# A graph layer and expert layer on one core: another order in the setup of the aggregation

**Profile.** How to read it: one execution, slowest core, us unless ns; L and a number is a source line. 1 busy time by engine, 2 the same in 40 slices (tenths; PEclk the granted TensorE clock), 3 DMA queues, 4 the chain that set the end, 5 groups by cost and what they waited for, 6 DMA issues and landing times. The chain is left out here.

```text
span 453.6 us, 8279 instructions
## 1 busy us (share of the span) xinstructions
PE 356.4 (79%) x2649; PEld 229.6 (51%) x2649; DVE 308.8 (68%) x707; ACT 245.5 (54%) x458; POOL 98.9 (22%) x116
## 2 busy tenths in 40 slices
PE   0015895999999999999985999994677868999820
PEld 0004563666666666666542555552445443777610
DVE  4799898767676767585103899996589551688830
ACT  1145784656556565565203987861687500888710
POOL 6750062000000000000002000001004664177770
PEclk9999997999999999999996999999599888999965
DMA  6999930000000000000007123000001223456410
GB/s 214 281 155 283 271 84 1 0 2 0 1 0 1 0 1 0 1 1 0 0 1 199 41 48 90 7 2 2 2 1 58 83 91 117 135 152 179 132 50 6
DMA packets 34126, 30.60 MB, mean 67 GB/s; under 512 B 12212, under 2 KB 30833, under 8 KB 34080
## 3 DMA queue, kind: packets, MB, share of 16 engines
q1 hardware_dynamic: 30516, 21.94, 19.1%
q0 software_dynamic: 3568, 8.13, 5.4%
HBM read 14.98 MB, written 16.66 MB: 70 GB/s over the span
## 5 line engine op out<-in xcount | busy, mean ns | idle before, releaser
L282 PE MATMUL h_ps<-at,xhl 128*128 (+1 forms) x800 | 150.8, 339 | 0.1
L321 ACT ACTIVATE at<-build_ps 128x500 f32 (+1 forms) x160 | 103.8, 730 | 64.3 <-PE build_ps L275 63.8
L282 PEld LDWEIGHTS h_ps<-at,xhl 128*128 (+1 forms) x800 | 76.1, 99 | 49.8 <-issue 3.6
L245 DVE TENSOR_TENSOR zoh<-iota,z 128x1008 f16<-128x1008 f16 x80 | 56.7, 709 | 46.2 <-PE build_ps L275 45.7
L275 PE MATMUL build_ps<-zoh,soh 128*128 128x126 f16 x640 | 54.3, 232 | 13.0 <-DVE soh L245 11.6
L275 PEld LDWEIGHTS build_ps<-zoh,soh 128*128 128x128 f16 x640 | 45.6, 104 | 25.7 <-DVE soh L245 11.5
L245 DVE TENSOR_TENSOR soh<-iota,slo 128x1024 f16<-128x1024 f16 x80 | 57.2, 715 | 0.0
L1301 POOL DMA_INDIRECT out_dram<-yT,hT x36 | 38.1, 1057 | 24.5 <-DVE yT L1721 16.3
L888 PE MATMUL up_ps<-hs,w1s 128*128 128x400 f16 x192 | 35.5, 345 | 6.9 <-DVE hs L965 6.9
L816 POOL MEMSET esum<- 128x9 f32 x1 | 0.1, 107 | 166.0 <-issue 166.0
L1290 POOL DMA_INDIRECT by_expert<-xt,row x25 | 25.3, 1012 | 40.1 <-DVE row L1654 33.7
(11 more groups left out here) (221 smaller groups left out, 534.4 us busy)
## 6 DMA issues: line engine op xcount, KB each, us to landing
by_expert<-nobody SPq DMA_DIRECT2D x2, 4144.0 KB, 25.8
hT<-by_expert SPq DMA_DIRECT2D x16, 259.0 KB, 3.6
xt<-in_x_dram SPq DMA_DIRECT2D x4, 640.0 KB, 5.0
xs<-in_L_ffn_W_dram SPq DMA_DIRECT2D x4, 512.0 KB
w<-in_L_gnn_W_dram SPq DMA_DIRECT2D x2, 512.0 KB, 7.4
out_dram<-yT,hT POOLq DMA_INDIRECT x36, 2.6
hT<-by_expert SPq DMA_DIRECT2D x4, 129.5 KB
xt<-in_x_dram SPq DMA_DIRECT2D x1, 512.0 KB
```

What stands on the lines that cost most here:

```text
L245: dve.tensor_tensor(to[:, u].rearrange("p b (i two) -> p b i two", two=2), iota16[:, 0:n].rearrange("p (i two) -> p i two", two=2).unsquee ...
L282: last = pe_.matmul(self.h_ps[:, g % 2, k, 0:GN], xhl[:, bass.ds(t, 1), part, k * P:(k + 1) * P].rearrange("p a b -> p (a b)"), self.at[:, ...
L321: act_.activation(to.rearrange("p t (b r) -> p b t r", r=W), fr.rearrange("p b (t r) -> p b t r", r=W), ACT.Copy).then_inc(self.s_at, 1)
```

**Old kernel.**

| | before |
|---|---|
| median of 3 runs | 453.07 us |
| profiled execution, its own time | 455.27 us |
| its span in the profile | 453.6 us |
| TensorE matmuls busy | 356.4 us (79%) |
| VectorE busy | 308.8 us (68%) |
| ScalarE busy | 245.5 us (54%) |
| GpSimd busy | 98.9 us (22%) |

**Computes.**

```python
# x (3125, 256); src, dst (50000,), sorted by dst
def gnn(node_feats, src, dst, eps, W1, b1, W2, b2, gamma, beta):
    neigh = segment_sum(node_feats[src], dst, num_segments=3125)
    h = (1.0 + eps) * node_feats + neigh
    h = relu(h @ W1 + b1) @ W2 + b2
    return batch_norm(h) * gamma + beta
x = x + gnn(layernorm(x), src, dst, ...)
x = x + ffn(layernorm(x), ...)        # each node goes to one of 32 experts
```

**Modification.** VectorE takes the statistics in two parts (10 tiles, then 15), and the second part stands between the steps of group 0. Edge chunk 0 is gathered and unpacked ahead of the other chunks; chunks 1 to 4 are turned and copied after steps 3, 5, 6 and 8 of group 0. Three of the five parts of x are normalised on ScalarE. The low part of x, which GpSimd subtracted, is subtracted on VectorE (`low`). The first batch of the nodes' own term is turned in group 0. ScalarE copies a build step with one instruction instead of two, for which the products lie 128 columns apart instead of 126. The unpack of chunks 2 to 4 comes after group 2 instead of ahead of it. The semaphores of the setup are cleared on GpSimd at the start of the dense layers.

```diff
             def build(self, pe, step, u, wait):
                 pe.wait_ge(self.s_oh, 2 * step + 2)
                 if wait:
-                    pe.wait_ge(self.s_at, 2 * step - 2)
+                    pe.wait_ge(self.s_at, step - 1)
                 for b in range(BPS):
-                    last = pe_.matmul(self.build_ps[:, u, b // QUAD, (b % QUAD) * ZP:(b % QUAD + 1) * ZP],
+                    last = pe_.matmul(self.build_ps[:, u, b // QUAD, (b % QUAD) * P:(b % QUAD) * P + ZP],
...
             def keep(self, act, g, i, u):
-                for q in range(2):
-                    to = self.at[:, g % 2, :, bass.ds((2 * i + u) * BPS * W + q * QUAD * W, QUAD * W)]
-                    fr = self.build_ps[:, u, q, 0:QUAD * ZP].rearrange("p (b z) -> p b z", z=ZP)[:, :, 0:Z]
-                    act_.activation(to.rearrange("p t (b r) -> p b t r", r=W),
-                                    fr.rearrange("p b (t r) -> p b t r", r=W), ACT.Copy).then_inc(self.s_at, 1)
+                to = self.at[:, g % 2, :, bass.ds((2 * i + u) * BPS * W, BPS * W)]
+                fr = self.build_ps[:, u].rearrange("p q (b z) -> p (q b) z", z=P)[:, :, 0:Z]
+                act_.activation(to.rearrange("p t (b r) -> p b t r", r=W),
+                                fr.rearrange("p b (t r) -> p b t r", r=W), ACT.Copy).then_inc(self.s_at, 1)
...
+            TA = 2 * XT
+            ROW_AT = {3: 1, 5: 2, 6: 3, 8: 4}
+            SELF_AT = {7: 0, STEPS + 1: 1, STEPS + 3: 2, STEPS + 5: 3, STEPS + 6: 4, STEPS + 7: 5, STEPS + 8: 6}
...
             # GpSimd
-                for c in range(BC):
+                def gather_line(c):
                     pool_.indirect_dma_start(
                         lines[:, c, :], None, dl, bass.IndirectOffsetOnAxis(ap=linei[:, c:c + 1], axis=0)
                     ).then_inc(s_lines[c], 16)
+                for c in range(3):
+                    gather_line(c)
...
+                pool.wait_ge(s_idx, 1)
+                gather_row(pool, 0, s_rows[0])
+                for c in range(3, BC):
+                    gather_line(c)
-                for c in range(BC):
+                for c in range(1, BC):
                     pool.wait_ge(s_idx, c + 1)
                     gather_row(pool, c, s_rows[c])
...
-                for i in range(XG):
-                    pool.wait_ge(s_hi, i + 1)
-                    t, n = i * XT, XT
-                    pool_.tensor_tensor(xhl[:, t:t + n, 1, :], xs[:, t:t + n, :], xhl[:, t:t + n, 0, :],
-                                        ALU.subtract).then_inc(s_lo, 1)
...
             # TensorE
-                for c in range(BC):
-                    pe.wait_ge(s_rowsf, c + 1)
-                    turn_row(c, turned_ps).then_inc(s_turned, 1)
-                one.tensor_group(pe, 0)
+                turn(0)
+                for step in range(STEPS):
+                    one.build(pe, step, step % 2, step >= 2)
+                    if step in ROW_AT:
+                        turn(ROW_AT[step])
+                    if step in SELF_AT:
+                        turn_self_when_ready(pe, SELF_AT[step])
...
             # ScalarE
+                def normalise(g):
+                    act.wait_ge(s_rstd, 1 if g < 2 else 2)
+                    for t in range(g * XT, (g + 1) * XT):
+                        act_.activation(xs[:, t, :], xt[:, t, 0:D], ACT.Identity, bias=nmr[:, t:t + 1],
+                                        scale=rstd[:, t:t + 1]).then_inc(s_xs[g], 1)
...
+                root_of(0)
                 keep_row(0)
-                act.wait_ge(s_var, 1)
-                act_.activation(root[:], var[:], ACT.Sqrt).then_inc(s_root, 1)
-                keep_row(1)
-                for g in range(EARLY):
-                    split(g)
-                for c in range(2, BC):
-                    keep_row(c)
-                one.scalar_group(act, 0)
-                act.wait_ge(s_selfw, 1)
+                split(0)
+                for step in range(STEPS):
+                    one.keep(act, 0, step // 2, step % 2)
+                    if step in ROW_AT:
+                        keep_row(ROW_AT[step])
+                    if step in SELF_AT:
+                        act.wait_ge(s_selfw, 1)
+                        keep_self(act, SELF_AT[step], selfT, s_selfT, s_self)
+                    if step == 2:
+                        normalise(1)
+                    if step == 4:
+                        split(1)
+                    if step == 6:
+                        root_of(1)
+                    if step == 8:
+                        normalise(2)
+                split(2)
                 for step in range(STEPS):
                     one.keep(act, 1, step // 2, step % 2)
-                    if step % 2 == 1 and step // 2 + EARLY < XG:
-                        split(step // 2 + EARLY)
+                    if step == 0:
+                        normalise(3)
+                        split(3)
+                    if step == 4:
+                        split(4)
...
             # VectorE
+                group_stats(0)
+                count(0)
+                group_stats(1)
+                variance(0)
+                count(1)
+                inverse(0)
+                layernorm(0)
+                count(2)
                 vec.wait_ge(s_turnedk, 2)
                 unpack_rows(link, 0, 1)
-                vec.wait_ge(s_late, 3)
-                one.vector_group(vec, 0)
+                vec.wait_ge(s_late, 2)
+                for step in range(STEPS):
+                    one.onehots(vec, step, step % 2, step >= 2)
+                    if step == 0:
+                        group_stats(2)
+                        count(3)
+                    if step == 1:
+                        count(4)
+                    if step == 2:
+                        group_stats(3)
+                    if step == 3:
+                        group_stats(4)
...
+                    if step == 4:
+                        variance(1)
+                    if step == 6:
+                        inverse(1)
+                    if step == 7:
+                        low(0)
+                    if step == 9:
+                        low(1)
+                for step in range(STEPS):
+                    if (STEPS + step) * BPS == P:
+                        vec.wait_ge(s_turnedk, 4)
+                        unpack_rows(link, 1, 2)
+                    one.onehots(vec, STEPS + step, step % 2, True)
+                    if step == 0:
+                        low(2)
+                    if step == 1:
+                        layernorm(4)
+                    if step == 3:
+                        low(3)
+                    if step == 5:
+                        low(4)
+                one.vector_group(vec, 2, s_self)
                 vec.wait_ge(s_turnedk, 2 * BC)
-                unpack_rows(link, unpacked, BC)
+                unpack_rows(link, 2, BC)
```

More of the change, by code:

```diff
@@ L91, in gnn_moe_kernel @@
     XT = T // XG
-    assert NP == T * P and D == 2 * P and EPART * EK == E and T % XG == 0 and QUAD * ZP <= 512
+    assert NP == T * P and D == 2 * P and EPART * EK == E and T % XG == 0 and QUAD * P <= 512 and ZP <= P
     RSTD, NMR, ID = D, D + 1, D + 2
@@ L114, in psum, with setup_sem @@
         return ctx.enter_context(nc.psum_tensor(name, shape, dt))
+    setup_sems = []
+    def setup_sem(name):
+        setup_sems.append(nc.alloc_semaphore(name))
+        return setup_sems[-1]
     def sem(name, ctx):
@@ L296, in pair @@
                             if first:
-                                pe.wait_ge(self.s_at, 2 * STEPS * g)
+                                pe.wait_ge(self.s_at, STEPS * g)
                             if first and g >= 3:
@@ L350, in gnn_moe_kernel @@
             one = Pass("", ctx)
+            turned_ps = one.h_ps[:, 0].rearrange("p k n -> p (k n)")
             counts_ps = one.h_ps[:, 0, 1, 256:512]
-            turned_ps = one.h_ps[:].rearrange("p i k n -> p i (k n)")
             selfT = one.h_ps[:, 1]
[L356 to L389, removed]
-            block = ctx.enter_context(nc.Block())
[L393 to L398, removed]
+            nmr = sb("nmr", [P, T], F32, ctx)
@@ new lines, in gnn_moe_kernel @@
+            TA = 2 * XT
+            s_heads = setup_sem("heads_in")
+            s_x = [setup_sem(f"x_in{g}") for g in range(XG)]
+            s_eps = setup_sem("eps_in")
+            s_w = setup_sem("weights_in")
+            s_tail = setup_sem("tail_zeroed")
+            s_const = setup_sem("constants_made")
+            s_hb = setup_sem("heads_compared")
+            s_hc = setup_sem("heads_counted")
+            s_line = setup_sem("lines_known")
+            s_lines = [setup_sem(f"lines_gathered{c}") for c in range(BC)]
@@ new lines, in gnn_moe_kernel @@
+            s_late = setup_sem("later_constants_made")
+            s_cnt = setup_sem("below_counted")
+            s_idx = setup_sem("rows_known")
+            s_rows = [setup_sem(f"rows_gathered{c}") for c in range(BC)]
```

(150 more changed lines are left out.)

**After the run.** New time over old: 1.0308, so slower.

The kernel is slower: 467.22 us, the median of 4 runs (465.44 to 474.31), against 456.42 us for the kernel before, timed in the same rounds. The ratio is 1.0308 with a 95% interval of 1.0266 to 1.0351, or 14 us. Some runs of either kernel were granted a lower mean clock and took longer (up to 481 us for the kernel before, at 0.87 instead of about 0.94), and the ratio leaves them out, which is why 14 us is more than the difference of the two medians. The profiled execution of the changed kernel took 474.31 us (span 472.7 us); TensorE's clock was granted at 0.50 from about 427 us on, and so its rows are read only up to the dense layers. The stretch behind is read from other profiles of the changed program.

A forecast was written before the change was run, and what follows sets the result against it. TensorE was taken as the bound from about 90 us, so group 1's end sets the time: 5.3 + 2.0 + 1 + 1 = 9.3 us gained, less 3.5 us, is 6 us, so 447 us, range 440.5 to 452.5 us.

The forecast's parts named there:

- the time moves by as much as group 1 ends earlier: Whole kernel: TensorE at 9 in nearly every slice from about 90 us, same matmuls, so group 1's gain sets the time.
- the first one-hots would start near 20 us: Setup on VectorE: first one-hots near 20 us instead of 37.0 us, 17 us earlier.
- most of this would be lost again in group 0: Group 0: one-hots, moved work and row chunks put first sums near 56 us instead of 52.45 us, 3.5 us lost.
- the square root behind three row chunks on ScalarE: Group 0: second part's root queues behind three chunks, and VectorE waits for it after its seventh step; no separate size.
- the 5.26 us wait for one-hots goes, and with it the slow restart: Group 1 on TensorE: the wait goes, and twelve sums take 2.19 us instead of 4.21 us; 5.3 + 2.0 us gained.
- the last unpack no longer delays group 2 (about 1 us): Start of group 2: moving the last unpack removes its delay, about 1 us gained.
- row gathers that come late: Group 0: gathers beside the one-hots come late, TensorE stands behind each turn; four chunks at 2.5 us more give 457 us.

**Why the prediction was wrong.**

The forecast was 447 us, 6 us faster; measured were 467.22 us, a ratio of 1.0308 (1.0266 to 1.0351). The main cause is that three waits for work of the setup, moved between the steps of the aggregation, held TensorE: they made the aggregation end 7.71 us later instead of 6 us earlier, a little over half of the 14 us. With all three taken away by moving three pieces of work to another step, it ended 14.78 us earlier than that, and the kernel was level with the one before (0.9994, 0.9947 to 1.0042). The forecast had also held that the time moves by as much as group 1 ends earlier, since TensorE stood at 9 in nearly every slice from about 90 us on. That failed too: 4.89 us were lost between the start of group 2 and the last add, and the rest behind the aggregation. (The page of the kernel before shows 9s up to 227 us and from 249 to 306 us; behind that, most slices stand at 4 to 8.)

- That the first one-hots would start near 20 us was right: 22.25 us instead of 37.01 us. The two 2.5 us operations beside GpSimd's subtraction are gone; the same two take 0.29 and 0.23 us now. The Trainium skill (SBUF — State Buffer, Who interferes with whom) says that a VectorE instruction in a mode that uses both of its port pairs contends with GpSimd, and that the one that issues first holds the shared pair for its whole instruction while the other blocks. The trace agrees in the times: before, the two took 2.58 and 2.52 us beside GpSimd's two subtractions (5.44 us together); which mode they ran in, no run shows.
- That most of this would be lost again in group 0 was right, but the size was short. The first sums were put at 56 us and came at 58.74 us. The prediction had named the square root behind three row chunks on ScalarE, but not sized it: VectorE waited 7.03 us for a root of 0.22 us. With the root moved ahead of two of the chunks the first sums came at 55.28 us. So 2.8 us of the forecast were lost here.
- The step that failed: "the 5.26 us wait for one-hots goes, and with it the slow restart", 7.3 us of the 9.3 us that group 1 was to gain. The wait came back as 4.29 us, with twelve sums in 3.87 us behind it: 1.3 us were gained, and 3.47 us in group 1 as a whole. The unpack was cheaper, as expected, but the prediction hadn't asked what stands ahead of it on VectorE: the last low part, which waits for the last split of x on ScalarE, and ScalarE had that behind a copy of turned x and a copy of a build step. VectorE waited 4.56 us there, and the unpack with it. With this one subtraction two steps later, the wait was gone and the aggregation ended 7.94 us earlier (0.75 us of it stood at the first sums already), so this wait is the largest single part of the 13.7 us by which the aggregation missed the forecast (6.0 us here, 4.9 us at group 3 and 2.8 us ahead of the first sums).
- Wrong in sign: "the last unpack no longer delays group 2 (about 1 us)". It delays group 3 instead. Before, its 5.4 us stood at the end of group 1, where TensorE was busy with turned x and waited 1.01 us, and the trace puts that wait down to ScalarE's copy of turned x. Behind group 2's one-hots TensorE has only its steady work; it waited 3.06 us there and then took 3.61 us for twelve sums that take 2.19 us. With the unpack put back alone, the aggregation ended 4.80 us earlier, but the time did not fall (ratio 1.0296).
- The strongest way to be slower that the prediction named, row gathers that come late, did not happen: ScalarE waited for no row chunk in group 0.
- Not foreseen at all: a hole of 1.5 us on TensorE after 7 matmuls of the dense layers, which the change doesn't touch. With it, the first dense product took 61.2 us instead of 58.6 us. It stood in all six profiles with the changed TensorE program (1.16 to 4.04 us), and 16 idle matmuls early in that program, which move all later instructions by 32 places, removed it in the one profile taken: the product took 58.4 us. So the hole hangs on where the instructions lie. That it is a wait for program is argued and not shown. In the changed kernel's trace two fetches of program fall at 252 to 253 us, when the transfers of weights moved about 300 GB/s; but such fetches also fall at 245 to 246 us in the kernel before and at 250 to 252 us in the one with the idle matmuls, while TensorE ran these matmuls without a break. The Trainium skill (Runtime: NRT & Kernel Launch, Instruction fetch mechanics) says that an engine's program is refilled in blocks by DMA and that a taken branch to a place that isn't loaded waits for its block. That would fit the hole, but no run shows a taken branch there or which fetch the engine waited for.

What is left of the 14 us, after 7.71 us and 2.6 us, is about 4 us. They lie behind the first dense product. In a second profile of the changed kernel the matmuls with the experts' weights took 51.9 us at a mean granted clock of 0.88, and with all three waits gone 52.1 us at 0.87, where the kernel before took 46.1 us at 1.00; with the square root moved alone the clock stayed at 1.00, and they took 47.5 us. Whether the lower clock follows from the change stays open; it wasn't tried. Each of the three moves alone left the lowest run within 2.3 us of the changed kernel's 465.44 us, against 14.4 us for all three together, and why their gains did not add up in the time stays open too.

**What to carry to other kernels.**

Work that is interleaved with a steady loop should be placed by what stands ahead of it on every engine that it passes: a result of 0.22 us that queues behind three other pieces can cost 7 us, and an unpack is as late as the instruction before it. Compare a move with the slack of the place that it goes to: the same 5.4 us of unpacking cost TensorE a wait of 1.3 us ahead of group 2, and a wait of 3.06 us with slow sums behind it ahead of group 3. When a change moves an engine's instructions, look for holes behind it that no engine explains, before counting a gain; and read a gain at the end of one stage against the time of the whole kernel.

**What was not expected of the hardware.**

The same matmuls of the dense layers, untouched by the change, took 12.8 us, or 10.1 us with 16 idle matmuls added 245 us earlier, which move them by 32 places in TensorE's program. In the changed kernel a wait of 3 to 5 us on TensorE cost its own length and 1.4 to 1.7 us more, since the twelve sums behind it took 3.61 and 3.87 us instead of 2.19 us; the granted clock was 0.60 and 0.64 in the 4 us after these two waits. It isn't always so: with the idle matmuls the same wait of 3.06 us was followed by twelve sums in 2.19 us, at a granted clock of 1.00. Where the wait was 1.28 us, the build behind it ran in its usual 0.61 us.
